# Nine batches routed inside the attention steps instead of ten, all nine counted for ten early pairs, and another ScalarE order at step one

## The edit

Nine batches are routed inside the steps (0 to 8, at steps 2, 3, 4, 6, 7, 8, 10, 11, 12) instead of ten (at steps 2, 3, 5, 6, 8, 9, 11, 12, 14, 15). All nine are counted at step 13, and ten pairs instead of eight are planned from that count. Seven batches instead of six are routed beside pairs. Expert numbers are loaded for ten slots at a time. The tenth batch's special handling between the steps and the first pair goes away, and the rows of all batches that are routed in the steps have their rank in the same PSUM bank. At step one ScalarE squares the first weights, and takes the tanh of the gates, behind two copies instead of ahead of them.

```diff
-    COUNTED = 8
+    COUNTED = 9
     COUNT_STEP = 13
-    EARLY = 8
+    EARLY = 10
-    AT_STEP = {2: 0, 3: 1, 5: 2, 6: 3, 8: 4, 9: 5, 11: 6, 12: 7, 14: 8, 15: 9}
-    AT_PAIR = {0: 10, 1: 11, 2: 12, 3: 13, 4: 14, 5: 15}
+    AT_STEP = {2: 0, 3: 1, 4: 2, 6: 3, 7: 4, 8: 5, 10: 6, 11: 7, 12: 8}
+    AT_PAIR = {0: 9, 1: 10, 2: 11, 3: 12, 4: 13, 5: 14, 6: 15}
+    UNROLL = 10
-    UNROLL = 8
...
# GpSimd, beside the pairs
-                if i == 0:
-                    scatter(IN_STEPS - 1)
...
# ScalarE, the steps
-                if n == 0:
-                    gates_of_branches()
...
                         act.activation(wv_s[:, :, D:D + E], wvg_ps, ACT.Copy).then_inc(s_wvg_copied, 1)
+                        squares(0)
+                        gates_of_branches()
...
-                if live(n + 1):
+                if n >= 0 and live(n + 1):
                     squares(n + 1)
...
# TensorE, rank() and VectorE, slots()
-                dst = step_rank_ps if m < IN_STEPS - 1 else rank_ps
+                dst = step_rank_ps if m < IN_STEPS else rank_ps
...
# TensorE, values() and the first pair
-                if m == B - 1:
-                    pe.wait_ge(s_place, IN_STEPS)
...
-                            pe.wait_ge(s_place, IN_STEPS - 1)
+                            pe.wait_ge(s_place, IN_STEPS)
                             to_hidden(range(4, KF), expert[u], k)
-                            pe.wait_ge(s_x2, B - 1)
-                            rank(IN_STEPS - 1)
...
# VectorE, the steps
+                if n == B - 1:
+                    second_moments(IN_STEPS)
...
             units()
-            second_moments(IN_STEPS)
...
# VectorE, the first pair
-                if at == 0:
-                    slots(IN_STEPS - 1)
-                if at == 0:
-                    mixed(i, expert[u])
-                    residual(B - 1)
...
-                    if pair(i) and at > 0:
+                    if pair(i):
                         mixed(i, expert[u])
+                    if at == 0:
+                        residual(B - 1)
```

More of the change, by code:

```diff
@@ L80, in gated_cross_attention_and_experts @@
     assert EARLY * N2 <= TOP_K * S * COUNTED - E * (N2 - 1) and len(AT_PAIR) + 2 <= EARLY
-    assert 2 * LATE >= 2 * LATE_PAIRS + SINGLES + E - 1 and PAIRS == 4 * EARLY and EARLY == 8
+    assert 2 * LATE >= 2 * LATE_PAIRS + SINGLES + E - 1 and EARLY == UNROLL
+    assert max(AT_STEP) == COUNT_STEP - 1 and IN_STEPS == COUNTED
     PARTS = [(0, 0), (1, 0), (0, 1)]
     CONSTS = 2
-    UNROLL = 8
     x_v = x.rearrange("b (t p) d -> b p t d", p=P)
@@ L1142, in slots @@
                 dve.wait_ge(s_rank, m + 1)
-                src = step_rank_ps if m < IN_STEPS - 1 else rank_ps
+                src = step_rank_ps if m < IN_STEPS else rank_ps
                 dve.tensor_tensor(place[:], src.rearrange("p (t e) -> p t e", t=KT),
```

## What the kernel has to compute

```python
x = x + tanh(g_xattn) * xattn(ctx, layernorm(x), wq, wk, wv)  # scores, softmax over keys, values
xt = layernorm(x).reshape(B * S, D)
scores = xt @ Wg.T
topk_scores, topk_idx = top_k(scores, 2)
gate = silu(einsum('td,ehd->teh', xt, W1))
up = einsum('td,ehd->teh', xt, W2)
y = einsum('teh,edh->ted', gate * up, W3)
w = einsum('tke,tk->te', one_hot(topk_idx, E), topk_scores)
x = x + tanh(g_ffn) * einsum('te,ted->td', w, y)
```

## The kernel as it stood

| | before |
|---|---|
| median of 3 runs | 585.4 us (584.75 to 587.25) |
| profiled execution | 586.21 us, span 584.5 us |
| TensorE busy | 560.3 us, 96% of the span |
| VectorE busy | 314.9 us, 54% |
| ScalarE busy | 312.5 us, 53% |
| GpSimd busy | 290.9 us, 50% |

### One profiled run, no edit

How to read it: one execution, slowest core, us unless ns; L and a number is a source line. 1 busy time by engine, 2 the same in 40 slices (tenths; PEclk the granted TensorE clock), 3 DMA queues, 4 the chain that set the end, 5 groups by cost and what they waited for, 6 DMA issues and landing times.

```text
span 584.5 us, 14520 instructions
## 1 busy us (share of the span) xinstructions
PE 560.3 (96%) x4641; PEld 488.4 (84%) x4641; DVE 314.9 (54%) x876; ACT 312.5 (53%) x438; POOL 290.9 (50%) x262
## 2 busy tenths in 40 slices
PE   6999998999889999999999999999999999999995
PEld 5787787888678898889889888989988998898884
DVE  2489887988888866833433433343343334333332
ACT  2687987788755555444453544445354444534442
POOL 3039898989878676542333243233324323333323
PEclk9999999999999999999999999999999999999999
DMA  7556888786524444533232323323332332322322
GB/s 236 183 171 185 282 261 251 217 280 194 186 65 147 86 96 115 163 48 66 38 48 49 55 40 48 67 39 47 51 54 39 48 66 40 47 40 46 55 31 28
DMA packets 52371, 61.49 MB, mean 105 GB/s; under 512 B 7632, under 2 KB 46160, under 8 KB 52304
## 3 DMA queue, kind: packets, MB, share of 16 engines
q1 hardware_dynamic: 34368, 38.15, 22.1%
q0 software_dynamic: 13296, 18.23, 18.4%
q10 hardware_dynamic: 4640, 4.20, 2.1%
HBM read 36.90 MB, written 23.66 MB: 104 GB/s over the span
## 4 chain that ended last, share of the span: by engine, by line
PE 69%; POOL 16%; issue 4%; DVE 4%; SPq 2%; DMA 2%; ACT 2%; POOLq 0%; DVEq 0%; ACTq 0%
PE psum L951 38%; PE psum L983 23%; POOL rows_by_expert L573 6%; PE psum L960 4%; POOL arena L583 4%; PE psum L867 3%; POOL rstd L553 2%; POOL xn2r L592 2%; DMA xa<-in_x 1%; POOL var_eps L550 1%; POOL xn2r L589 1%; PE psum L969 1%; POOL var_eps L551 1%; DMA rows_by_expert<-xn2r,slot_i 1%; SPq L431 0%
## 5 line engine op out<-in xcount | busy, mean ns | idle before, releaser
L615 POOL DMA_INDIRECT out<-w_in,id_s x71 | 130.1, 1832 | 233.8 <-ACT w_in L770 129.9
L951 PE MATMUL psum<-arena,w_hi 128*128 128x256 f16 x1408 | 211.7, 273 | 2.4 <-issue 1.4
L951 PEld LDWEIGHTS psum<-arena,w_hi 128*128 x1408 | 137.6, 98 | 19.3 <-issue 3.2
L951 PE MATMUL psum<-arena,w_lo 128*128 128x256 f16 x704 | 134.5, 273 | 0.0
L701 ACT ACTIVATE arena<-psum 128x1024 f16<-128x1024 f16 (+1 forms) x39 | 36.9, 947 | 102.3 <-PE psum L867 99.0
L1388 DVE SCALAR_TENSOR_TENSOR arena<-psum,h_unit,arena 128x1280 f32<-128x1280 f32 x32 | 49.6, 1551 | 63.6 <-PE psum L951 63.5
L573 POOL DMA_INDIRECT rows_by_expert<-xn2r,slot_i x64 | 72.0, 1125 | 18.2 <-issue 17.6
L951 PEld LDWEIGHTS psum<-arena,w_lo 128*128 x704 | 69.0, 98 | 8.1
L823 PE MATMUL psum<-arena 128*128 128x264 f32 x256 | 64.6, 397 | 2.5 <-DVE halves L1059 2.2
L746 ACT ACTIVATE arena<-psum,w_unscale 64x256 f32<-64x256 f32 x32 | 14.9, 467 | 86.3 <-PE psum L951 86.3
L983 PE MATMUL psum<-w_hi,arena 128*128 x396 | 59.1, 273 | 1.0 <-ACT arena L760 1.0
(11 more groups left out here) (194 smaller groups left out, 857.4 us busy)
## 6 DMA issues: line engine op xcount, KB each, us to landing
xa<-rows_by_expert SPq DMA_DIRECT2D x71, 136.0 KB, 2.3
w_in<-in_W1T SPq DMA_DIRECT2D x8, 704.0 KB, 4.9
w_in<-in_W2T SPq DMA_DIRECT2D x8, 640.0 KB, 5.1
w_in<-in_W3T SPq DMA_DIRECT2D x8, 640.0 KB
arena<-in_ctxT SPq DMA_DIRECT2D x16, 256.0 KB, 6.0
xa<-in_x SPq DMA_DIRECT2D x16, 256.0 KB, 6.2
out<-xa ACTq DMA_DIRECT2D x16, 256.0 KB, 5.2
out<-w_in,id_s POOLq DMA_INDIRECT x71, 4.3
```

Source lines behind the costliest of these rows:

```text
L615: pool.indirect_dma_start(out=out[:, :], out_offset=bass.IndirectOffsetOnAxis(ap=id_s[:, t8:t8 + 1], axis=0), in_=y_s[:, t8 % 4, :], in_of ...
L951: ins = pe.matmul(flat_ps[:, j * N2:(j + 1) * N2], w12[w_part][:, c, bass.ds(e * (2 * H) + j * P, P)], xg_t[:, k, x_part, c, :], start=(q ...
```

## Expected

TensorE was taken as the limit over the whole span, but a GpSimd chain with hardly any slack at the end of the steps. 585.4 + 10 (ninth batch) - 1.5 (given back) = 593.9 us, range 587.5 to 598.0.

## On the chip

The kernel now needs 2.4% more time.

The kernel after took 601.09 us (median of 10 runs, 596.24 to 602.25); the kernel before took 586.07 us beside it (584.75 to 587.61). The ratio is 1.0243, with a 95% interval of 1.0218 to 1.0268: slower by 15 us. The profiled execution after took 599.33 us, with a span of 597.6 us; the one before had 586.21 and 584.5.

A forecast was written before the change was run, and what follows sets the result against it.

The forecast's parts named there:

- GpSimd has no slack ahead of the first gather: From 33.9 to 153.3 us, GpSimd is busy 102.89 us, issues scatters for 8.5 us, and waits for data only 4.9 us.
- the ninth batch costs about 10 us there: Ahead of the first gather, one more routed batch costs GpSimd 7.5 to 13.9 us, taken as 10; pairs start that much later.
- 1.5 us would be given back: At steps 14 and 15, routing leaves, saving VectorE work and part of TensorE's 1.6 us router-row waits; 1.5 us taken off.
- the first term: The 10 us added for one more batch in GpSimd's work ahead of the first gather.
- the other order at step one is worth nothing: At step one, ScalarE's changed order of squares, tanh and copies gains nothing; 0 us in the forecast.
- The way to a faster kernel: GpSimd's early gap and nearly empty last steps absorb the added batch, 2.62 and 1.6 us waits go: 581.2 us; faster 0.07.

## Looking back

### Why the prediction was right in direction and too small

The time rose by 15.0 us (2.4%) where 8.5 us was forecast; 601.1 us lies above the range that ended at 598.0.

**The main cause: GpSimd's full queue, entered more densely, stretches the attention steps.** Normalising and splitting rows, issuing scatters, and the reciprocal deviations that every step needs all stand in one ordered queue. With three of four steps routed instead of two of three, VectorE waits for GpSimd more, and TensorE waits for VectorE. VectorE's waits in the steps for reciprocals, for row passes and for landed scatters grew from 7.8 to 18.8 us. TensorE waited 8.5 us for the weights' scale instead of 2.2, and three steps in a row took 10.6 to 12.4 us instead of 9.0 to 9.1. The first gathered rows were turned on TensorE 11.56 us later. Two runs show the cause. Only the new order, put into the kernel before with its eight batches, cost 8.5 us (594.9 against 586.4). Halving GpSimd's row passes brought the kernel after from 601.1 to 586.4 us, and the kernel before from 586.7 to 580.9 us, so the distance fell from 15.0 to 5.5 us. That it is the place of the small operations in the queue is read from the timelines; no run moved the reciprocals ahead of the row work and scatters.

**That GpSimd has no slack ahead of the first gather** was right. It had been read from 102.9 us of work and 8.5 us of issue gaps in 119.4 us, and from a chain that ran through it. The kernel before with half of the row passes left out took 5.8 us less, which confirms it.

**That the ninth batch costs about 10 us there, whether the steps stretch or TensorE waits longer** was near in size (11.56 us), but it was put down to the wrong thing. The prediction priced one more batch in a queue and gave the denser order no price of its own. The new order with only eight batches ahead of the gather cost 8.5 us, although its last scatter for the gather ended at 150.94 us, earlier than the 153.3 us of before. With the two side parts taken out of the kernel after (ScalarE's new order at step one and the loads of ten numbers), the ninth batch, two more early pairs and a seventh batch beside the pairs came to 1.7 us on top of that (596.6 against 594.9 us), which is not clear of the noise. The end of the queue is not the only thing that TensorE waits for: small operations inside it are needed every step, and what matters for them is how much work stands ahead of each. Of the 11.56 us, 10.90 lie ahead of the wait for the gather, in longer steps, and 0.66 are a longer wait.

**That 1.5 us would be given back**, by steps 14 and 15 without routing and by shorter waits for router rows, was the step that failed. The waits for router rows did fall, from 1.6 to 0.2 us. But the last steps got no shorter: the last two turnings of x are 8.26 us apart in both kernels, and from the last one to TensorE's arrival at the gather it took 9.74 us instead of 9.20. Behind the gather the kernel after needs 426.15 us and the kernel before 424.61 us, so 1.5 us were lost where 1.5 us were to be won: 3 us off. In the trace new gaps of 1.1 and 1.0 us on TensorE stand behind the wider register loads, for which the sum had no term, and waits for the copies of turned rows grew by 0.8 us. With the expert numbers loaded five at a time instead of ten these gaps are gone, but the part behind the gather took 426.76 us, so what they cost in the end stays open. With 1.6 us for the size of the first term, 10 against 11.56 us, this makes up the 13.1 us between the two profiled executions against the 8.5 us forecast. The median moved by 1.9 us more: the profiled execution after was 1.8 us faster than its median. The kernel's runs scatter over 6 us (596.24 us at a mean granted clock of 0.990, 602.25 at 0.987, 601.33 at 0.980).

**That the other order at step one is worth nothing** stays open. With the old order the kernel took 598.6 us instead of 601.1, with intervals that overlap. With the old order and the numbers loaded five at a time together it took 596.6 us; by the ratios the two side parts, both put at nothing, have some 3 us.

**The way to a faster kernel** that the prediction named, an early gap and empty last steps that absorb the ninth batch, did not come: the early gap of 4.88 us stayed as it was, and the denser order opened a second one of 2.89 us behind it. The profile names no releaser for it; by the program GpSimd waits there for VectorE's moments of the batch that is routed at step 4.

The row work would be shorter elsewhere. The Trainium skill's "GPSIMD Engine Reference", section "8. Key points", says that elementwise work is structurally about twice as fast on VectorE. The trace agrees roughly: the subtraction that makes the low halves of a batch's rows took 1.15 us on GpSimd and 0.69 us on VectorE, where the batches among the pairs have it. No run here moved that work inside the steps, where VectorE is itself busy for four fifths of the time (105.04 of 131.8 us).

### What to carry to other kernels

When an ordered queue is full, look for the small operation in it that another engine needs in every round, and price a denser schedule by how much is put ahead of that operation; the total work and the end of the queue don't show it. Try the new order with the old amount of work before adding both at once. A register load has its duration in a row of the trace, and it should be compared with what the engine has queued; and when a gap is closed, look whether the part of the kernel around it became shorter too.

### What the runs showed of the hardware that was not expected

**Register loads.** On TensorE's queue, eight registers took 0.60 us (0.774 us the first time), and the last load of seven 1.192 us. Ten took 1.264, 2.422 and 1.097 us, and a load of nine 2.181 us; of these four only the loads of 2.422 and 2.181 us opened a gap. In the kernel after with five numbers loaded at a time, five took 0.782 and 0.613 us where the list was read from entries 0 and 20, and 1.232 to 1.502 us from entries 5, 10, 15, 25 and 30; the one of 1.502 us had a gap of 0.27 us behind it. So width is not all; the start of the load seems to matter, which no run isolated. The source line of the loads, before and then after (count, then ns least, median, most):

```profile
L395 PEldq TENSOR_LOAD <-e_i x5: 598/607/1192, 160.3 to 525.6; - x5
```

```profile
L396 PEldq TENSOR_LOAD <-e_i x4: 1097/1722/2422, 171.9 to 515.2; - x4
```

The Trainium skill's "DMA: Bandwidth & Descriptors", section "Latency and other measured facts", gives about 600 ns as the floor of such a load; on TensorE's queue three loads of eight, of 598 to 607 ns, agree with it.

**GpSimd beside VectorE.** The same row pass over 128 rows took 1.21 us at least and 3.74 us at most in the kernel before. The long ones fall together with VectorE's low parts of the weights:

```profile
51.04 4.95 POOL L583 TENSOR_SCALAR arena<-xa,mv,rstd 128x256 f32<-128x256 f32 x2
51.52 1.80 DVE L1079 SCALAR_TENSOR_TENSOR w_lo<-w_in,w_scale,w_hi 128x704 f16<-128x704 f32 x2
53.25 1.81 DVE L1086 SCALAR_TENSOR_TENSOR w_lo<-w_in,w_scale,w_hi 128x1536 f16<-128x1536 f32 x1
```

The Trainium skill's "GPSIMD Engine Reference", section "8. Key points", says that GpSimd shares its SBUF interfaces with VectorE and contends with its instructions of two SBUF inputs. These rows are in keeping with that. So is the kernel after: its passes over 128 rows, which hardly meet those instructions of VectorE, took 1.254 us at most, while the subtraction for the low halves, which met one of them twice, took 2.74 and 2.73 us there and about 1.15 us otherwise. No run moved only the overlap.

**The clock behind a wait.** In the kernel before with nothing changed but the order of routing, four matmuls behind a 2.02 us wait took 2.13 us, where the same four took 1.16 us behind a 2.00 us wait in the kernel after:

```profile
67.93 2.13 PE L823 MATMUL psum<-arena 128*128 128x264 f32 x4 [2.02 <-DVE halves L1059]
```

The granted clock of the 20 us around them was 0.83, a mixture of its two levels, 1.2 and 2.4 GHz; in the kernel after it was 1.00 in the same 20 us. In that profile TensorE was busy for 566.0 us against 560.3 us before, for the same 4641 instructions: part of the 8.9 us by which the span grew was not waiting but slower matmuls. They did not come on top of all the waiting: the turnings of x kept nearly the times that they have in the kernel after, and TensorE's next wait was 0.84 us instead of 2.07.
